# Attention units by a table of seven shared PSUM banks, in a new order, with fewer filler matmuls

**Profiler page.** The page is one execution under the profiler, slowest core; times in us unless marked ns, Lnnn a source line. Parts: engine busy times, 40 slices in busy tenths (PEclk is TensorE's granted clock), DMA queues, the critical chain, the costliest instruction groups (busy, mean ns, idle before and its releaser), DMA issues.

```text
span 1033.5 us, 15598 instructions
## 1 busy us (share of the span) xinstructions
PE 875.4 (85%) x5533; PEld 605.7 (59%) x5574; DVE 634.2 (61%) x1341; ACT 375.8 (36%) x596; POOL 272.4 (26%) x339
## 2 busy tenths in 40 slices
PE   5389968889869808888699999999998798896998
PEld 2367745445457604555677777777776444553665
DVE  7666576677754585344555555555555677777544
ACT  3122236666603322444132232322222276664000
POOL 6444201111143231002014444444441011113020
PEclk9999968999969958999689999999999699998799
DMA  7523100000321000000033535353430000002001
GB/s 199 117 74 107 56 1 3 4 4 3 81 57 31 11 0 1 3 2 33 1 97 114 145 109 140 107 140 107 140 107 21 1 3 3 4 3 65 20 1 41
DMA packets 21141, 55.70 MB, mean 54 GB/s; under 512 B 4434, under 2 KB 8618, under 8 KB 20774
## 3 DMA queue, kind: packets, MB, share of 16 engines
q1 hardware_dynamic: 21084, 54.94, 18.7%
HBM read 51.46 MB, written 2.90 MB: 53 GB/s over the span
## 4 chain that ended last, share of the span: by engine, by line
PE 73%; DVE 15%; issue 6%; ACT 3%; POOL 1%; DMA 1%; SPq 0%; ACTq 0%; DVEq 0%; POOLq 0%
PE ps L79 14%; PE ps L80 13%; PE ps L81 13%; PE ps L887 7%; PE ps L1024 6%; PE ps L970 4%; DVE mx L1555 3%; PE ps L925 2%; PE ps L903 2%; DVE bst L1326 2%; PE ps L739 1%; PE ps L1120 1%; PE ps L944 1%; DVE root L1341 1%; PE ps L990 1%
## 5 line engine op out<-in xcount | busy, mean ns | idle before, releaser
L1555 DVE TENSOR_REDUCE mx<-ps 128x2 f32<-128x512 f32 (+1 forms) x320 | 196.5, 659 | 113.3 <-PE ps L925 68.7
L1264 ACT ACTIVATE e<-ps 128x1024 f32<-128x1024 f32 (+1 forms) x160 | 156.2, 983 | 56.1 <-PE ps L970 36.0
L79 PE MATMUL ps<-zhl,wh 128*128 128x512 f32 x352 | 144.4, 410 | 0.0
L628 POOL TENSOR_TENSOR wh<-raw,one 128x768 fp32r<-128x768 f32 (+1 forms) x48 | 69.2, 1441 | 276.0 <-PE ps L81 255.7
L80 PE MATMUL ps<-zhl,wh 128*128 128x512 f32 x352 | 141.2, 401 | 0.0
L81 PE MATMUL ps<-zhl,wl 128*128 128x512 f32 x352 | 140.8, 400 | 0.0
L1220 ACT CAST qT<-e 128x512 fp32r<-128x512 f32 x96 | 59.5, 620 | 207.9 <-DVE e L1495 195.4
L1502 DVE TENSOR_TENSOR qT<-e,qT 128x512 fp32r<-128x512 f32 x96 | 86.5, 901 | 65.9 <-ACT qT L1220 64.5
L1483 DVE TENSOR_TENSOR e<-e,ps 128x512 f32<-128x512 f32 x80 | 55.0, 688 | 78.9 <-PE ps L81 78.9
L631 POOL TENSOR_TENSOR wl<-raw,wh 128x768 fp32r<-128x768 f32 (+1 forms) x48 | 97.9, 2039 | 3.8
L887 PE MATMUL ps<-mask_k,identb 128*128 128x512 bf16 x253 | 75.9, 416 | 26.1 <-DVE mx L1555 19.4
(11 more groups left out here) (187 smaller groups left out, 1309.9 us busy)
## 6 DMA issues: line engine op xcount, KB each, us to landing
qT<-wsc SPq DMA_DIRECT2D x38, 512.0 KB, 4.1
raw<-in_experts SPq DMA_DIRECT2D x40, 384.0 KB, 4.4
kbuf<-kst SPq DMA_DIRECT2D x8, 832.0 KB
raw<-in_experts SPq DMA_DIRECT2D x8, 256.0 KB, 3.4
raw<-in_experts SPq DMA_DIRECT2D x4, 512.0 KB, 3.7
kbuf<-kst SPq DMA_DIRECT2D x2, 800.0 KB
qT<-mT SPq DMA_DIRECT2D x80, 8.0 KB
x<-in_x SPq DMA_DIRECT2D x2, 512.0 KB, 4.7
```

What stands on the lines that cost most here:

```text
L79: pe.matmul(out, Lh, Rh, start=start and first, stop=False, skip_group_check=True)
L628: pool.tensor_tensor(wh[:, eb, 0:cols], raw[:, eb, 0:cols], one[:, :].broadcast_to([P, cols]), ALU.mult).then_inc(sem(f"f{L}_hi{eb}"), 1)
L1264: act.activation(dst, src, ACT.Exp, scale=hd.scale).then_inc(sem(f"a_e{half}"), 1)
L1555: dve.tensor_reduce(columns, rows, AX_X, ALU.max).then_inc(sem("a_max"), 1)
```

**Old kernel.**

| what | value |
|---|---|
| time, median of 3 | 1036.7 us |
| the profiled execution | 1035.33 us, span 1033.5 us |
| TensorE busy | 875.4 us, 85% of the span |
| VectorE busy | 634.2 us, 61% |
| ScalarE busy | 375.8 us, 36% |
| GpSimd busy | 272.4 us, 26% |
| mean granted TensorE clock | 0.927 of full speed |
| fillers (line 887) | 253 records of matmuls, 294 weight loads |

**Computes.**

```python
# layers 1 and 3: 32 query heads, 8 key heads, head width 8
scores = jnp.einsum('bkgsd,bktd->bkgst', qh, kh) / sqrt(8)
out = jnp.einsum('bkgst,bktd->bkgsd', softmax(scores, axis=-1), vh)
x = x + out
# layer 2: 16 query heads, 4 key heads, head width 16, norms and rotation first
scores = jnp.where(causal, scores * 0.25, -1e30)
out = softmax(scores) @ v, then @ w_out.T
```

**Modification.** In layers 1 and 3 every use of a bank is now given a fixed place in a table of seven banks: the second scores and the other uses share banks 0 to 6, and each use waits only for the last reader of its own bank. The order of work differs between even and odd iterations on TensorE, VectorE and ScalarE. Queries are turned in even iterations, mT in odd ones. The fillers become eight at the entry of each attention, ahead of the wait for the first operands, then 5, 5, 5, 5, 3, 3 in the first six iterations, and then one in every iteration in layers 1 and 3, none in layer 2. Layer 2 keeps its ring and order; there two 256-column score matmuls of one operand become one of 512 (or 256) columns.

```diff
 ST_BANK = 3
 OT_BANK = 7
 LAG = 4
+ENTRY = 8
+EARLY = (5, 5, 5, 5, 3, 3)
+STEADY = 1
+MAX_BANKS = ((2, 6, 2, 3), (6, 2, 3, 0))
+ST_BANKS = (0, 1, 4, 5)
+TB_BANK, MT_BANK, SUM_BANK = 5, 1, 4
+FIRST_BANKS = (2, 1)
+READ_ORDER = ((0, 1, 2, 3), (1, 3, 0, 2))
...
-        return ((s + 3) // 2,) if s % 2 and (s + 3) // 2 < 16 else ()
+        return (s // 2 + 1,) if s % 2 == 0 and 1 < s // 2 + 1 < 16 else ()
...
-    def take(self, key, signal, count, marked=True):
-        self.turns[key] = len(self.read)
-        self.read.append((signal, count))
+    def take(self, key, bank, signal, count, marked=True):
+
+        self.banks[key] = bank
+        self.earlier[key] = self.reader.pop(bank, None)
+        self.reader[bank] = (signal, count)
         if marked:
             self.marks[key] = len(self.marks) + 1
 
+    def oldest(self):
+
+        if self.causal:
+            self.turn += 1
+            return (self.turn - 1) % RING
+        return next(iter(self.reader))
+
+    def take_max(self, s, c):
+        if s < self.units:
+            at = c if self.causal else READ_ORDER[s % 2].index(c)
+            bank = self.oldest() if self.causal else MAX_BANKS[s % 2][c]
+            self.take(("max", s, c), bank, "a_max", self.chunk0 + s * self.chunks + at + 1)
+
+    def take_scores(self, s, half):
+        U = s - LAG
+        if 0 <= U < self.units:
+            for i in (2 * half, 2 * half + 1):
+                bank = ST_BANK + i if self.causal else ST_BANKS[i]
+                self.take(("st", U, i), bank, f"a_e{half}", self.unit0 + U + 1, False)
+
+    def take_step(self, s):
+        if self.step_at(s) is not None:
+            self.take(("mT", self.step_at(s)), self.oldest() if self.causal else MT_BANK, "a_mT",
+                      self.step0 + self.step_at(s) + 1)
+
+    def take_sum(self, s):
+        g = self.group_at(s)
+        if g is not None:
+            self.take(("sum", g), self.oldest() if self.causal else SUM_BANK, "a_div", self.group0 + g + 1)
+
+    def take_rows(self, s):
+        for n in self.tb_at(s):
+            self.take(("tb", n), self.oldest() if self.causal else (FIRST_BANKS[n] if n < 2 else TB_BANK), "qT_ready",
...
+            elif s % 2 == 0:
+                self.take_max(s, 0)
+                self.take_rows(s)
+                self.take_sum(s)
+                self.take_max(s, 1)
+                self.take_scores(s, 0)
+                self.take_max(s, 3)
+                self.take_max(s, 2)
+                self.take_scores(s, 1)
+            else:
+                self.take_max(s, 0)
+                self.take_max(s, 3)
+                self.take_max(s, 1)
+                self.take_step(s)
+                self.take_max(s, 2)
+                self.take_scores(s, 1)
+                self.take_scores(s, 0)
+                self.take_sum(s)
...
                 def to_rows(n, extra):
 
                     b, cp = divmod(n, 4)
+                    free(hd, ("tb", n))
+                    out = ps[:, hd.bank(("tb", n)), :]
+                    if n == 0:
+                        pe.wait_ge(sem("az"), hd.tile0 + 1)
+                    fill(out, extra)
                     if n % 4 == 0:
...
-                def max_head(U, c):
-
+                def max_head(U, c, extra=0):
+
+                    if U >= hd.units:
+                        return
                     b, g = operands(U)
                     i = (2, 3, 0, 1)[c]
                     free(hd, ("max", U, c))
                     out = ps[:, hd.bank(("max", U, c)), :]
+                    fill(out, extra)
...
                 def scores(U, half):
 
                     b, g = operands(U)
                     if half == 0 and U % 2 == 0:
                         pe.wait_ge(sem(hd.m_sem(U // 2)), 32 * hd.m_uses(U // 2))
-                    if U >= 1:
-                        pe.wait_ge(sem(f"a_e{half}"), hd.unit0 + U)
+                    for i in (2 * half, 2 * half + 1):
+                        free(hd, ("st", U, i))
                     for tt in (0, 1):
                         for i in (2 * half, 2 * half + 1):
                             r = slice(32 * i, 32 * i + hd.R + 2)
-                            ins = pe.matmul(ps[:, ST_BANK + i, tt * S:(tt + 1) * S],
+                            ins = pe.matmul(ps[:, hd.bank(("st", U, i)), tt * S:(tt + 1) * S],
                                             kbuf[r, g, b * S + tt * P:b * S + (tt + 1) * P], qT[r, b, g, :],
                                             start=tt == 0, stop=tt == 1, skip_group_check=True)
...
-                    for i in (0, 1):
-                        for r in (0, 1):
-                            ins = pe.matmul(banks[r][:, i, :], kbuf[rows[r], k, b * S + tt * P:b * S + (tt + 1) * P],
-                                            qT[rows[r], b, 2 * k + i, tt * P:S], start=False, stop=i == 1,
-                                            skip_group_check=True)
+                    for r in (0, 1):
+                        ins = pe.matmul(banks[r], kbuf[rows[r], k, b * S + tt * P:b * S + (tt + 1) * P],
+                                        qT[rows[r], b, 2 * k:2 * k + 2, tt * P:S], start=False, stop=True,
+                                        skip_group_check=True)
                     ins.then_inc(sem(f"a_st{tt}"), 1)
...
-                    to_rows(n, 4 if n else 0)
+                    to_rows(n, 0 if n else ENTRY)
                 for s in hd.iterations():
                     sU, vU = s - LAG, s - LAG - 1
-                    extra = 4 if not hd.causal or s < LAG else 2
-                    scores_in(sU, 0)
+                    extra = EARLY[s] if s < len(EARLY) else STEADY * (s < hd.units and not hd.causal)
+                    n, g = hd.step_at(s), hd.group_at(s)
                     if s < hd.units:
                         queries_in(s)
-                    maxima_in(s, 0)
-                    values(vU, 0)
-                    values(vU, 1)
-                    scores_in(sU, 1)
-                    maxima_in(s, 1)
-                    if hd.step_at(s) is not None:
-                        turn_max(hd.step_at(s), 0 if hd.tb_at(s) else extra)
-                    if hd.group_at(s) is not None:
-                        turn_sums(hd.group_at(s))
-                    for n in hd.tb_at(s):
-                        to_rows(n, extra)
+                    if hd.causal:
+                        scores_in(sU, 0)
+                        max_causal(s, 0)
+                        values(vU, 0)
+                        values(vU, 1)
+                        scores_in(sU, 1)
+                        max_causal(s, 1)
+                        if n is not None:
+                            turn_max(n, 0 if hd.tb_at(s) else extra)
+                        if g is not None:
+                            turn_sums(g)
+                        for k in hd.tb_at(s):
+                            to_rows(k, extra)
+                    elif s % 2 == 0:
+                        max_head(s, 0, extra)
+                        for k in hd.tb_at(s):
+                            to_rows(k, 0)
+                        if g is not None:
+                            turn_sums(g)
+                        max_head(s, 1)
+                        scores_in(sU, 0)
+                        max_head(s, 3)
+                        max_head(s, 2)
+                        scores_in(sU, 1)
+                        values(vU, 0)
+                        values(vU, 1)
+                    else:
+                        max_head(s, 0, extra)
+                        max_head(s, 3)
+                        max_head(s, 1)
+                        if n is not None:
+                            turn_max(n, 0)
+                        max_head(s, 2)
+                        scores_in(sU, 1)
+                        values(vU, 0)
+                        values(vU, 1)
+                        scores_in(sU, 0)
+                        if g is not None:
+                            turn_sums(g)
...
+                    if hd.causal:
+                        sums_out(s)
+                    elif s % 2 == 0:
+                        for n in hd.tb_at(s):
+                            rows_out(n)
+                    else:
+                        max_out(s)
+                    for half in (0, 1) if hd.causal or s % 2 == 0 else (1, 0):
                         if 0 <= sU < hd.units:
                             act.wait_ge(sem(f"a_st{half}"), hd.unit0 + sU + 1)
                             if sU >= 2:
                                 act.wait_ge(sem("a_pv"), hd.unit0 + sU - 1)
                             w = S if hd.causal and half else 2 * S
                             dst = e[:, sU % 2, half, 0:2 * w].rearrange("p (a b) -> p a b", a=2)
-                            src = ps[:, ST_BANK + 2 * half:ST_BANK + 2 * half + 2, 0:w]
+                            bank = hd.bank(("st", sU, 2 * half))
+                            src = ps[:, bank:bank + 2, 0:w]
```

(109 more changed lines are left out.)

**Forecast.** No engine was saturated: TensorE and VectorE waited on each other through a ring of three banks, with fillers ahead of useful work. Gains of 37 + 4 + 1, or 42 us, gave 995 us, range 976 to 1016 us.

**Effect.** Slower: a run takes 2.5% more time than it did.

The change takes 1061.22 us, the median of 4 runs (1060.39 to 1065.53), against 1036.46 us before: a ratio of 1.0247, 95% interval 1.0217 to 1.0277. It is slower by 25 us. Every ratio in this document leaves out slow runs, those more than 1.5% above the fastest run of the same kernel, so it can differ a little from the quotient of two medians. The prediction was 995 us, with a range of 976 to 1016 us and 0.05 for slower.

The account below looks back on a forecast made before the run.

Parts of the forecast that it names:

- The gain at full clock: Attention of layers 1 and 3: a pair of units falls from 7.54 to 6.4 us, 37 us over both layers.
- Layer 2: Layer 2, bound by TensorE: loses some 20 fillers and hides a few short matmuls, 4 us gained in all.
- fillers stood in the cycle ahead of useful work: Layers 1 and 3: VectorE waits for matmuls behind fillers; cutting six per two units frees 1.3 us of TensorE time.
- a filler was put at 0.21 us: Attention of layers 1 and 3: four fillers take 1.02 us, three 0.81 us, so one costs 0.21 us.
- full clock would hold: Attention of layers 1 and 3: TensorE, busy for some 85% of the cycle as in layer 2, keeps full clock.
- the other case: Layers 1 and 3: full clock no longer granted, mean 0.6, 9.0 us a pair, 1084 us in all; chance of slower 0.05.
- full clock sooner: Start of layer 3: eight fillers ahead of the operand wait may save 2 to 4 us; early groups cost about that.

Follow-up runs that it names:

- run 16: Not a run label: in the run with added fillers ahead of the last stage, TensorE "had run 16 matmuls of 8 or 16 columns" from 989.9 to 991.7 us.

**Why the prediction was wrong.**

**The main cause.** The kernel became slower because TensorE's clock was at half for about 291 us in place of 150 us, mostly in stretches where TensorE had work almost without a pause. In the attention of layer 3 that was 75 us (before 20.5 us), and a pair of units (two key heads, the step in which the attention repeats) took 10.98 us there in place of 6.57 us. With the banks and order of the change and the fillers of before, the kernel took 1032.1 us against 1035.8 us of before; with the new plan of fillers it took 1061.2 us against 1036.5 us. So what cost the time is the new plan of fillers (matmuls whose result is not used), not the banks or the order. (With the order of before and the new plan it took 1047 to 1160 us in four runs of one program, which points the same way.) Two single edits of the plan each took the loss away. With 16 fillers back to back at the seventh unit the change took 1023.3 us: the clock rose within 3 us of the burst in layer 3 and held for 106 us. With no filler at all after the sixth unit it took 1014.7 us. So dense work at the place where the clock is low is one way to lift it, but it is not shown to be what the plan lacked, since the clock also rose and held with fewer fillers. Of the 25 us, 16.8 us were lost in the last expert stage, whose work is the same: it took 88 to 110 us in the eight kernels, 105.4 us in this one, and how the plan of fillers in the attention reaches it is not shown.

**The gain at full clock was right.** The prediction put a pair at 6.4 us, 1.15 us less than before. It is 6.57 us, 0.97 us less, some 15.5 us in each of layers 1 and 3, so 31 in place of 37 us. (Against the mean pair of before, 7.71 us, it is 1.14 us less, and the 37 us are nearly met.) Layer 2 was put at 4 us and gained 3.7 us. The reading that fillers stood in the cycle ahead of useful work was right too, and they cost more than their streaming time: a filler was put at 0.21 us, and without the two of each pair it takes 5.76 us, 0.40 us less for each. The place matters, not only the number: with eight fillers a pair takes 7.19 us when they stand at the transposes, as before the change, and 7.87 us when they stand at the head of the units.

**The clock was the step that failed.** The prediction said that full clock would hold since TensorE remains busy for some 85% of the cycle, and gave 0.05 to the other case. The busy share was no measure for it. At full clock TensorE was in fact busy for 64.47 of 64.50 us, not 85%; at half clock it was busy for 31 of 31 us in layer 1 and for 73 of 75 us in layer 3, and the clock did not rise for tens of microseconds. VectorE and ScalarE, busy for 54 and 50 of those 64.5 us at full clock, then wait for TensorE. The price is worked out so: in layer 3 the clock was low for 53 us after the first value matmul, 4.8 pairs at 10.98 us, each 4.4 us too long, or 21 us; in layer 1 31 us, 2.8 pairs, or 12 us. What is left of the two attentions' difference, 6 and 7 us, is put down to their last iterations (an estimate by subtraction), where the clock was low for 14 and 20.5 us and the change has no fillers; counted against the mean pair of before, it is some 3 us more in each and the gain as much larger. The last expert stage, not touched, lost 16.8 us. Together that is 63 us. Gains of 31, 4 and 3.5 us stand against it, and 25 us are left. The prediction named this case itself, as the one in which the kernel ends slower: full clock no longer granted, 9.0 us a pair and 1084 us. Its mechanism was the right one, and its chance of 0.05 was too low; it left out that the clock falls for a stretch, not for good, and that a stage behind the changed one can lose as well.

**Eight fillers at the entry.** The prediction hoped for full clock sooner. After the change the clock is full at 141.5 us in layer 1 in place of 162.5 us, but falls at 148.5 us, after a wait of 1.8 us for VectorE's first reduces, and again at 165.5 us. First value matmuls come at 165.6 us in place of 165.9 us. So they brought nothing there that could be told from noise: four more profiled runs with the same instructions up to that place had their first value matmul between 166.0 and 169.6 us, and with the fillers of before it came at 169.0 us. In layer 3 they brought 0.7 us at most: the stretch from the last value matmul of layer 2 to the first of layer 3 went from 342.3 to 341.6 us.

**More fillers are no way out, none is better than one.** With four in every later unit of the change's plan the clock held for 99 and 115 us, at 7.87 us a pair, and the kernel took 1065.9 us. With none it took 1014.7 us at 5.76 us a pair, though the mean clock was only 0.886. At half clock the two fillers of a pair cost more still: 10.98 us with them, 9.20 us without.

**What stays open** is what ends a stay at half clock. The Trainium skill ("TensorE: Matmul & The Clock Gate", section "What's actually happening") says that activity releases the throttle. The burst of fillers agrees, as the clock rose 2.1 us after it began; the last stage does not: TensorE ran its dense 512-column matmuls without a pause from 971.8 us and was at half clock until 1015.5 us, in the kernel before for only 4 us of the same work. Over the eight kernels the low stretch at or around this stage's start was 17, 17, 20.5, 44.5, 47.5, 48, 58 and 68.5 us long. The same page of the Trainium skill (section "Seeing it yourself") warns that the throttle has been seen stuck at a ratio of 1/4 for more than 50 us. No trace here shows that ratio; long stays they do show, at half clock, of up to 194.5 us. Why one program should meet a short stay in one run and a long one in the next, as with the change plus busy fillers (116 us at half clock in layer 1, 31 us in the run without them, with the same instructions up to there), no run here tells. Each kernel has one profile, so how long its stays are in its other runs is known only from their mean clocks. The kernel of the change was not timed again beside the later runs; the kernel before was, and agrees within 0.2% (1036.5, 1035.8 and 1035.0 us). Nor was the plan of entry and early groups tried apart from the thinned later ones, or the burst together with no fillers after it.

**What to carry to other kernels.**

Before fillers are taken out or moved, ask of each stage two things: where in it the clock is lifted, and whether dense work stands there; being busy did not by itself lift the clock here (73 of 75 us at half clock). Try a burst once at that place, and no filler at all, before a filler in every iteration, and price a filler where it stands (0.18 to 0.40 us at full clock here for 0.21 us of streaming, and 0.89 us at half). Give such a change a wide range, look at the clock line first, and time a kernel that spends long stretches at half clock in several runs: one program here spread from 1047 to 1160 us.

**What the runs showed of the hardware that was not expected.**

- The clock stayed at half for up to 194.5 us while TensorE was busy for 187.9 us of it, and for 47.5 us without any idle time.
- It also rose after 41 us without a filler and held for 58 us, where with one filler a unit it took 75 us to rise.
- The same work met both fates: the last expert stage came to full clock 4 us after its first dense matmul in one kernel and 44 us after it in another.
- One program took 1047.4, 1092.7, 1158.1 and 1159.6 us, with mean clocks of 0.910, 0.854, 0.777 and 0.776.
- TensorE went from full to half clock in the middle of dense work: at 993.5 us of the run with added fillers ahead of the last stage, with no wait longer than 0.3 us since 989.9 us. In those 3.6 us it had run 16 matmuls of 8 or 16 columns (989.9 to 991.7 us) and then 512-column ones back to back.
